# Attention in a fused block: scores summed in place, and the rows two batches ahead turned before the projection

## The diff under test

The four scores of a batch are written by the summing instruction right into the score array, at a column computed from the loop's register; the small tile `s4`, the wait and the copy go. On TensorE the transpose of the rows of b + 2 comes ahead of the projection of b, with a wait for the low half of the divided rows, which are in the same banks. On VectorE the low half of the rows of b + 2 comes ahead of the residual of b.

```diff
--- before.py
+++ after.py
@@ -42,7 +42,7 @@
 VEC = sum(VECS)
 LN_STEPS = 2 * T + 7
 ROW_STEPS = 2 * T + 1
-FFN_STEPS = 3 * T + 2
+FFN_STEPS = 3 * T + 1
 HALF_STEPS = 6
 SCALE_STEPS = 17
 HAWK_LN_STEPS = 7
@@ -159,7 +159,7 @@
         moments = dict(st=([P, T, 6], F32), mv=([P, T, 2], F32), ve=([P, T], F32), sd=([P, T], F32), r0=([P, T], F32),
                        r1=([P, T], F32), rstd=([P, T], F32))
         ln_a = tensors(ctx, nc, "ln_a_", **moments, nb=([P, T], F32))
-        ln_b = tensors(ctx, nc, "ln_b_", st=([P, T, 6], F32), mv=([P, T, 2], F32), s4=([P, T], F32))
+        ln_b = tensors(ctx, nc, "ln_b_", st=([P, T, 6], F32), mv=([P, T, 2], F32))
 
         gamma_h, gamma_l, forget, b1, conv_b, gates_b, conv_w = [
             kept["vec"][:, c:c + n] for c, n in zip(np.cumsum([0] + VECS[:-1]).tolist(), VECS)]
@@ -263,6 +263,8 @@
         def _(pe):
             def turn(n, src, ready, done):
                 pe.wait_ge(ready, T * (n + 1))
+                if src is w.xn and not (isinstance(n, int) and n < 2):
+                    pe.wait_ge(s.a_pilo, KC * (n - 1))
                 for k in range(KC):
                     for t in range(T):
                         mm = nc.tensor.transpose(tp[k][:, t * P:(t + 1) * P], src[:, t, k * P:(k + 1) * P], g.ident[:, :])
@@ -331,9 +333,9 @@
                 turn(b, w.pi, s.a_pi, s.a_tpi)
                 if more:
                     keys_values(b + 1, range(1, T))
-                project(b)
                 if far:
                     turn(b + 2, w.xn, s.a_xn, s.a_tp)
+                project(b)
 
             pe.wait_ge(ws.c_id, 5)
             turn(0, w.xn, s.a_xn, s.a_tp)
@@ -502,9 +504,9 @@
                 split_pi(b)
                 if prev:
                     ffn_moments(nc, v, b - 1, g, w.xp, s.a_ffn)
-                residual(b)
                 if far:
                     split_x(b + 2)
+                residual(b)
 
             nc.vector.memset(w.kv[:, :, :, P:], 1.0).then_inc(s.a_ones, 1)
             v.wait_ge(ws.ld_x0, 16)
@@ -636,9 +638,7 @@
     for t in range(T):
         v.wait_ge(step, base + 2 * T + 1 + t)
         nc.vector.scalar_tensor_tensor(xp[:, :], xs[t], u.mv[:, t, 0:1], g.token[:, :], ALU.subtract, ALU.mult,
-                                       accum_out=u.s4[:, t:t + 1]).then_inc(step, 1)
-    v.wait_ge(step, base + 3 * T + 1)
-    nc.vector.tensor_copy(g.score[:, cols], u.s4[:, :]).then_inc(step, 1)
+                                       accum_out=g.score[:, bass.ds(b * T + t, 1)]).then_inc(step, 1)
     wait_apart(v, g.loaded, step, base + FFN_STEPS)
```

## The computation

```python
qkv = relu(einsum('bnc,oc->bno', layernorm(x), qkv_weight))      # b=8, n=512, c=256, 32 heads of 8
vk = einsum('bnhe,bnhd->bhed', v_pad, k)                          # v_pad: v and a column of ones
vk_q = einsum('bhed,bnhd->bnhe', vk, q)
x = x + (vk_q[..., :8] / (vk_q[..., 8:] + 1e-15)).reshape(b, n, c) @ proj_weight.T + proj_bias
s = einsum('bnd,d->bn', layernorm(x), routing_token)              # scores of the routed layer
```

## Where the time went without the edit

| what | value |
|---|---|
| time, median of 3 runs | 902.72 us (899.8 to 904.22) |
| profiled execution: its time, its span | 900.87 us, 899.1 us |
| busy share over the span: PE, DVE, ACT, POOL | 82%, 76%, 57%, 40% |
| mean granted TensorE clock | 0.928 of full speed |
| copy of the scores (L641), count and mean | 6, 1920 ns |
| starts of the copy in the loop's five passes | 65.37, 83.85, 103.67, 123.53, 142.24 us |
| mask's two products (L448) in four passes | 2.20, 2.20, 0.37, 0.37 us |
| TensorE idle ahead of the mix (L308), of the pass at 91.69 us | 0.87 us, released by the mask |

### One profiled run, no edit

How to read it: one execution, slowest core, us unless ns; L and a number is a source line. 1 busy time by engine, 2 the same in 40 slices (tenths; PEclk the granted TensorE clock), 3 DMA queues, 4 the chain that set the end, 5 groups by cost and what they waited for, 6 DMA issues and landing times. The chain is left out here.

```text
span 899.1 us, 14253 instructions
## 1 busy us (share of the span) xinstructions
PE 732.8 (82%) x4632; PEld 651.4 (72%) x4632; DVE 679.5 (76%) x1558; ACT 516.1 (57%) x956; POOL 363.2 (40%) x242
## 2 busy tenths in 40 slices
PE   3998899637849999978989999989536756999996
PEld 2787788526739999976767787778435646999996
DVE  5588997787775778757459999999788686676653
ACT  5443344146764656555778988878425764656643
POOL 2734322077433353312156543353328633443320
PEclk9999999868979999998999999999757886999999
DMA  9101000000020000000000000000000001000101
GB/s 348 68 1 52 0 0 1 0 1 0 1 82 1 1 0 0 1 1 1 1 0 1 1 1 0 0 0 1 1 0 1 1 22 61 26 24 23 47 24 48
DMA packets 8638, 18.98 MB, mean 21 GB/s; under 512 B 768, under 2 KB 5376, under 8 KB 7952
## 3 DMA queue, kind: packets, MB, share of 16 engines
q1 hardware_dynamic: 8448, 18.39, 5.8%
q10 hardware_dynamic: 144, 0.02, 0.0%
HBM read 14.17 MB, written 4.23 MB: 20 GB/s over the span
## 5 line engine op out<-in xcount | busy, mean ns | idle before, releaser
L1276 ACT ACTIVATE h_gh<-h_hid,g_vec 128x256 fp32r<-128x256 f32 x128 | 60.9, 476 | 98.8 <-PE h_hid L83 98.7
L1339 DVE TENSOR_TENSOR h_gl<-h_hid,h_gh 128x512 fp32r<-128x512 f32 x64 | 43.8, 687 | 65.9 <-ACT h_hid L1277 64.8
L83 PE MATMUL h_yg<-g_w_h,h_gh 128*128 128x256 f32 x256 | 75.4, 295 | 7.3 <-DVE h_gl L1339 6.8
L969 DVE SCALAR_TENSOR_TENSOR l_junk<-l_exp,l_u,l_kth 8x512 f32<-8x512 f32 x100 | 73.8, 738 | 4.6 <-ACT l_exp L895 1.3
L1856 POOL TENSOR_TENSOR h_si<-h_si,h_xc 128x512 f32<-128x512 f32 x21 | 35.9, 1733 | 98.9 <-ACT h_si L1654 98.9
L83 PE MATMUL h_hid<-h_yg_h,g_w_h 128*128 128x256 f32 x256 | 71.5, 279 | 1.3 <-DVE h_yg_l L1331 1.3
L83 PE MATMUL h_yg<-g_w_l,h_gh 128*128 128x256 f32 x256 | 72.1, 282 | 0.0
L83 PE MATMUL h_yg<-g_w_h,h_gl 128*128 128x256 f32 x256 | 72.0, 281 | 0.0
L83 PE MATMUL h_hid<-h_yg_l,g_w_h 128*128 128x256 f32 x256 | 71.2, 278 | 0.0
L83 PE MATMUL h_hid<-h_yg_h,g_w_l 128*128 128x256 f32 x256 | 71.1, 278 | 0.0
L1733 DVE SCALAR_TENSOR_TENSOR h_xc<-k_light,g_vec,h_xc 128x512 f32<-128x512 f32 x72 | 65.4, 972 | 1.8 <-ACT h_xc L1644 1.0
(11 more groups left out here) (315 smaller groups left out, 2617.2 us busy)
## 6 DMA issues: line engine op xcount, KB each, us to landing
k_keys<-key_rows SPq DMA_DIRECT2D x14, 256.0 KB, 4.5
out<-g_x SPq DMA_DIRECT2D x7, 512.0 KB, 2.9
g_x<-in_x SPq DMA_DIRECT2D x2, 1536.0 KB, 11.9
raw_ff<-in_w SPq DMA_DIRECT2D x2, 1152.0 KB, 16.9
raw_ff<-in_gw SPq DMA_DIRECT2D x1, 1152.0 KB, 5.2
g_x<-in_x SPq DMA_DIRECT2D x2, 512.0 KB, 5.2
raw_qkv<-in_qkv SPq DMA_DIRECT2D x1, 768.0 KB, 5.6
raw_ff<-in_iw SPq DMA_DIRECT2D x1, 768.0 KB, 4.3
```

Source lines behind the costliest of these rows:

```text
L83: mm = nc.tensor.matmul(out, st, mv, start=first and n == 0, stop=last and n == len(flat) - 1, skip_group_check=True)
L969: nc.vector.scalar_tensor_tensor(w.junk[:, :], exps, u, w.kth[:, :], ALU.min, ALU.mult, accum_out=w.u[:, (j + 1) % 2:(j + 1) % 2 + 1]).the ...
L1276: nc.scalar.activation(w.gh[:, p % 2, u % 2, :], whole, ACT.Gelu, bias=g.b1[:, u:u + 1])
L1339: nc.vector.tensor_tensor(w.gl[:, p % 2, :, :], hid[p % 2][:, :].rearrange("p (u s) -> p u s", u=2), w.gh[:, p % 2, :, :].bitcast(F32), AL ...
```

## A guess before measuring

The attention loop was taken as bound by a chain through TensorE and VectorE together. Hole replaces hole, the mask wins 1 to 3 us, the copy about 0.2, the first batch can lose about 1: 901.5 us, between 895 and 908.

## On the chip

The kernel needs nearly the same time, 0.37% less.

| | kernel before | kernel with the change |
|---|---|---|
| time, median of 16 runs each | 902.67 us (899.11 to 904.54) | 899.43 us (893.50 to 902.32) |
| ratio | 1 | 0.9963, 95% interval 0.9948 to 0.9979 |
| profiled execution: time, span | 900.87 us, 899.1 us | 900.42 us, 898.7 us |
| VectorE busy | 679.5 us | 666.2 us |
| end of the last mask (L449, now L451) | 164.46 us | 165.19 us |

The kernel got faster by 0.37%, 3.2 us by the medians. The two profiled executions show nearly none of it: their spans differ by 0.4 us, and the attention stage, taken at the last mask, even ends 0.7 us later. That is the first thing to learn here: a pair of traces is one draw of each kernel.

A forecast was written before the change was run, and what follows sets the result against it.

The forecast's parts named there:

- One hole replaces the other: Loop passes: TensorE's 1.70 us low-half wait becomes 1.8 us idle before the transpose; next queries at about 109.1 against 109.03 us.
- The copy's 2.3 us are a stall, not work, and may fall on a neighbour: VectorE's score copy, 2.34 us in the loop, 0.17 unrolled: a stall of some 2 us that may move to a neighbour.
- Counting only 0.2 us for the copy: Removing VectorE's score copy was credited with only about 0.2 us, for the copy itself.
- What is left to win is the mask, up to 0.9 us in a late pass: Mask products follow head sums, not the low half: up to 0.9 us saved per late-mask pass, 1 to 3 us in all.
- The first, unrolled batch loses about 1 us: First, unrolled batch, where no moments stand in VectorE's way: the change can lose about 1 us.
- Slower, if the stall lands on the mask in each pass: Copy's stall moves to the mask, 1 us a pass, plus idle TensorE: about 908 us; slower by over 0.5%, chance 0.22.

## Afterwards

### Why the prediction was right, and what it missed

Three names first. The low half is the difference that VectorE writes of the rows two batches ahead, and TensorE's next queries wait for it. The mask is VectorE's work between the head sums and the mix, two matmul groups on TensorE. GpSimd adds the bias (2.4 us) and splits weights (up to 3.5 us) meanwhile.

The main cause of the measured 0.9963 is TensorE's granted clock. With the attention stage cut out by itself, the profiled execution of the old order shows two falls to 1.2 GHz in the loop, one behind 1.97 us of waiting for the mask, one behind 1.80 us of waiting for the low half; with the change it shows none. Six useless matmuls ahead of the wait for the low half, with nothing of the change, brought this cut kernel from 200.21 to 194.88 us, where the change brought it to 195.36, and the whole kernel to 0.9957 of its time before.

In the whole kernel the change was not seen to remove a fall: in both profiled executions the clock falls once ahead of the loop (0.68 from 30 to 35 us) and is 1.00 from 40 to 165 us. What speaks for the clock there, besides the useless matmuls, are the times of the executions whose clock is on record. At the same mean clock the two kernels take the same time: at 0.924, nine executions of the kernel before took 900.40 to 903.04 us and three with the change 901.72 to 902.32; at 0.928, 899.64 and 900.85 against 900.42 and 900.76. What differs is the clock, 0.917 to 0.928 over 35 executions before and 0.924 to 0.945 over 16 with the change.

- **901.5 us, between 895 and 908, within 0.5% the likeliest.** 899.43 us were measured, inside the range, and 0.37% faster. The 1 us or so of gain that was forecast was about a third of the 3.2 us measured. That these 3.2 us stayed inside the range was luck, as nothing in the sum stood for the clock.
- **One hole replaces the other.** Right. TensorE's wait of 1.70 us for the low half became one of 1.66 us for the last normalized tile (1.8 us had been forecast), and at full clock four loop passes take 77.28 us with the change and 76.77 us before.
- **The copy's 2.3 us are a stall, not work, and may fall on a neighbour.** Right. The traces put it down to GpSimd's bias addition, which ends 0.02 to 0.03 us before the copy in all five loop passes (125.85 and 125.87 us in one); no run moved that addition. In the new kernel the stall fell on one score of one pass (2.58 us), and in the other passes the last score began ahead of GpSimd's instruction.
- **Counting only 0.2 us for the copy.** Right for this order, wrong for the old one. With the scores summed in place and nothing else changed, the kernel took 893.95 us against 902.01. About half of it is read in the attention stage: four passes fell from 76.77 to 72.74 us, as the residual (the projection added to the rows), the low half and then the mask came earlier, the mask ahead of GpSimd's weight split in two of the four passes. This gain is not the clock alone: at a mean clock of 0.924 and 0.926 these executions took 896.71 and 898.01 us, where the kernel before took 900.40 or more. Nor is the 0.2 us of the copy's own work saved, as the four scores take 0.4 us longer in the loop when they are summed in place (2.48 against 2.07 us). The new order takes the low half off the chain, and with it the copy's worth: the order alone took 897.99 us, and the two together are no faster (ratios 0.9945 and 0.9963, with overlapping intervals).
- **What is left to win is the mask, up to 0.9 us in a late pass.** This step failed. The mask follows the head sums now, but GpSimd's weight split holds it all the same: its two products take 2.02 us against 2.20, the split ends at 91.79 and they at 91.96 us, and the two late passes take 20.15 and 20.15 us against 20.19 and 19.87.
- **The first, unrolled batch loses about 1 us.** Not seen: from its mask to the next, 20.47 us before and 20.51 with the change, both with one fall of the clock, and 18.99 and 19.01 us in the cut kernels, with none.
- **Slower, if the stall lands on the mask in each pass.** It did not; of the four passes, the mask was held in the same two as before.
- **The step that was not there.** The prediction summed durations at one clock, taken from a trace in which the clock is 1.00 from 40 to 165 us. The term it lacked is the price of a fall: in the cut kernel, a pass in which the clock fell took 22.43 us against 19.87 of the same pass at full clock, and 4.85 us lie between the medians of the two cut kernels. The forecast was near because the two orders are indeed about equal at full clock; its reason for the small gain, the mask, was the wrong one.

The Trainium skill, page "TensorE: Matmul & The Clock Gate", section "What's actually happening", states that the lower clock is the default, that activity releases it, and that the gate's timing is not tied to the kernel's start; the traces agree in so far as the same wait does not always bring a fall: ahead of the loop TensorE waits 2.03 us before and 2.34 us with the change, and the clock falls, but behind 2.14 us with the order alone changed and 2.09 us with the filling it does not. The mean clock of the same cut kernel differs from execution to execution too, 0.913 to 0.927.

Why the new hole of 1.66 us brought the clock down in none of the traces, when an old one of 1.80 us did once, is not settled. The wait of 1.97 us for the mask, behind which the other fall came, is gone in the new order. In the passes where the mask is late, the old order has its second hole (0.56 to 0.88 us, ahead of the mix) less than 3 us behind the first, and the new order has about 7 us of work between its two (from 84.10 to 91.19 us). With the first of the old order's holes filled and the second left, the clock stayed up, which fits; but the distance was not varied by itself, and each kernel was profiled once.

Nor is it shown which falls the change removes in the whole kernel, and where the difference between 4.85 us in the stage and 3.2 us in the whole kernel goes. The clock rises and falls behind the stage as well (0.92 on average after 180 us in both traces), and the runs of the whole kernel spread by 5 to 9 us.

### What to carry to other kernels

A hole in TensorE's work is paid twice when the clock falls behind it, so compare the granted clock of several executions, not one trace of each kernel; a few useless matmuls in the hole tell quickly whether the clock or the chain is the price. A tiny VectorE instruction that takes 2 us, as the copy here, may be standing behind a GpSimd instruction: look for the row that ends with it before giving it a price, and either remove it or put work behind it that nobody waits for. Two cures of the same wait do not add up; here the smaller edit alone did better than both.

### What the runs showed of the hardware that was not expected

- The clock fell behind a wait of 1.80 us that ended at 88.26 us, in a pass without any longer one: the granted clock is 0.50 from 89.5 to 96.0 us, and a 128x512 matmul took 0.63 us instead of 0.39. Behind 1.80 us of the same wait in the next pass it stayed at 1.00.
- A tensor-tensor instruction with one input in PSUM and one in SBUF went on while GpSimd was in its addition (the residual at 103.82 us, two of 0.65 us), where a copy of 128x4 elements stood for 2.3 us. An operand in PSUM is not enough: the mask's products, with a scalar from PSUM, were held.
- A hold seems to work both ways: where a score started 0.17 us ahead of GpSimd's addition, the addition took 2.58 us instead of 2.38.
